# A decoder layer whose engine queues come from a list schedule: seven passes in place of one

## The chip, the core and the metric

One core of a Trainium2 chip runs the whole program. The metric is the device time of one execution in microseconds (us), as the median of repeated runs. TensorE is called PE here, VectorE DVE, ScalarE ACT, GpSimd POOL, and SP is the engine that issues most of the transfers.

## The reference, cut to what matters

The input is x of 4 sequences (batches) of 512 tokens by 512 features, and a context of 4 x 512 x 256.

```python
x = x + _L0_attn_ref(_layernorm(x), ...)                # latent attention, one head of 64
x = x + _L0_xattn_ref(ctx_1024, _layernorm(x), ...)     # state-space scan over the context, gated by x
x = x + _L0_ffn_ref(_layernorm(x), ...)                 # 32 experts, 4 for each token, and a shared one

# in _L0_xattn_ref: 512 channels, 16 states each, 512 tokens one after the other
dA = jnp.exp(d[..., None] * A)
state = state * dA + (d * u)[..., None] * b[:, None, :]
y = jnp.einsum('bdn,bn->bd', state, c)
```

## The kernel before

The program has two blocks. The first (the function decoder_layer) does everything but the experts, the second (expert_block) the 32 experts, one after the other, whose results are added to the output by an indirect transfer each. The second begins when every queue of the first has ended.

In the first block the recurrence is cut into 64 steps for each batch: 4 groups of 128 channels times 16 states, so 256 steps in all. A step is six jobs: POOL multiplies the input (`scan_in`, L711), ACT makes the decay (`decay`, L910), DVE runs the 512 tokens (`scan`, L1223), PE spreads C over the partitions (`c_bcast`, L1425), DVE multiplies with it (`times_c`, L1232), and PE sums over the states (`state_sum`, L1434). The buffers between them let `scan_in` run three steps ahead of `scan` and `decay` two; `times_c` may be three ahead of `state_sum`.

All else is split into jobs too, and a job is a name, a batch and a number. The front of a batch makes what its steps need: `conv` (L953), `u_gate` (L958), `x_proj` (PE), `x_copy` (ACT), `split` (L970 to L979), `dt_proj` (PE), `dt_exp` (ACT, its last line is L808), `e_round` (L986), `e_rest` (POOL, L657), `ln` (ACT, L812), `log1p` (POOL, L662), `dt` (L990) and `dtu` (L996). The first step of a batch needs the first `dtu`, and `ln` waits for all four `e_rest`. The attention of a batch ends with `attn_out` (PE, L1359) and `x1` (DVE, L1077), after `x_bias` (POOL, L691). The gate is `g_norm` and `g_tanh` (ACT, L877), `g_mul` (L1081), `g_T` (PE, L1297), `y_gate` (L1087) and `y_add` (L1095). The routing is `route` and `slots` (L1110 to L1197), then 16 `scatter` (POOL, L699), and the shared expert is `ffn_gate`, `ffn_up` (PE, L1401), `ffn_tanh`, `ffn_silu` (L1202), `ffn_h` (L1211), `ffn_down` (PE, L1414), `ffn_add` (L1215) and `store` (SP, L602).

The order of all jobs on each of the five queues is fixed when the program is built. `schedule` places one job after another with a table of costs (`COST`) and of latencies (`LANDS`, `HANDOFF`, `OWN`): at each turn it takes, on each engine, the jobs that could start first (within 0.05), and among them one by rules: on DVE other work goes ahead of a step as long as a budget (`side`) lasts, and within either kind the one with the earliest `due` goes first, then the one with the most work behind it (`tall`). Three PSUM banks are handed out on the way (`GENERAL`), and the same assignment is built into the program. Each engine then runs its jobs in that order and waits at semaphores; an operation that waits holds all that stand behind it on its engine. The costs are a plan alone: no instruction depends on them but by its place.

Of the kernel before, what the change touches and what calls it, by code (L numbers as in the profile page):

```python
# [24 lines left out]
B, T, D = 4, 512, 512  # L25
TT = T // P
# [4 lines left out]
E, TOPK, G, CAP = 32, 4, 4, 128  # L31
# [58 lines left out]
ENGINE = {task: engine for engine in COST for task in COST[engine]}  # L90
# [8 lines left out]
LOOP = ("c_bcast", "state_sum", "decay", "scan", "times_c", "scan_in")  # L99
SIDE_PER_STEP, SIDE_MOST = 1.25, 2.5  # L100
GENERAL = (5, 6, 7)

READER = {
    "in_proj": "u_copy", "x_proj": "x_copy", "dt_proj": "dt_exp", "b_bcast": "b_copy",
# [154 lines left out]
def cost(job):  # L259
    return COST[ENGINE[job[0]]][job[0]]  # L260


def schedule():

    after = jobs()
    then = {j: [] for j in after}
    for j, wanted in after.items():
        for w in wanted:
            then[w].append(j)
    left = {j: len(w) for j, w in after.items()}  # L270
    tall, ready = {}, [j for j in after if left[j] == 0]
    line = []
# [43 lines left out]
    while any(pending.values()):  # L316
        best = None
        for engine, waiting in pending.items():
            if not waiting:
                continue  # L320
            starts = []
            for j in waiting:
                start = max(can[j], free[engine])
                if j[0] in READER:
                    start = max(start, min(bank_free.values()))
                if j[0] in SHARES_PORT:
                    start = max(start, port["pool"])
                if engine == "pool":
                    start = max(start, port["dve"])
                starts.append((start, j))  # L330
            first = min(s for s, _ in starts)
            if first == float("inf"):
                continue
            now = [(s, j) for s, j in starts if s <= first + 0.05]
            loop = [x for x in now if x[1][0] in LOOP]
            others = [x for x in now if x[1][0] not in LOOP]
            if engine == "dve" and loop and others and side <= 0:
                others = []
            if engine == "dve" and others:
                loop = []  # L340
            if loop:
                others = []
            start, j = max(loop or others, key=lambda x: (-due(x[1]), tall[x[1]], x[1]))
            if best is None or start < best[0]:
                best = (start, engine, j)
        assert best, "no bank comes free"
        start, engine, j = best
        pending[engine].remove(j)
        order[engine].append(j)
        ended = start + cost(j)  # L350
        free[engine] = ended
        issued[j] = ended
        if engine == "pool":
            port["pool"] = ended
        if j[0] in SHARES_PORT:
            port["dve"] = ended
        ends[j] = ended + LANDS.get(j[0], 0.0)
        if engine == "dve":
            if j[0] == "scan":
                side = min(side + SIDE_PER_STEP, SIDE_MOST)  # L360
            elif j[0] != "times_c":
                side -= cost(j)
        if j[0] in READER:
            bank = min((g for g in GENERAL if bank_free[g] <= start), key=lambda g: bank_free[g])
            bank_of[j], bank_before[j] = bank, bank_user.get(bank)
            bank_user[bank], bank_free[bank] = j, float("inf")
        for opened in closes.get(j, []):
            bank_free[bank_of[opened]] = ends[j] + HANDOFF
        for n in then[j]:
            left[n] -= 1  # L370
            if left[n] == 0:
                admit(n)
# [1356 lines left out]
```

## Time and profile before

| what | before |
|---|---|
| median of 3 runs | 1169.62 us (1164.85 to 1171.13) |
| the profiled execution | 1164.07 us |
| its span, first to last instruction | 1161.5 us |
| busy: PE, DVE, ACT, POOL | 893.7, 818.7, 445.8, 556.9 us |
| mean granted clock of TensorE | 0.809 of full speed |

The profiled execution is one run, 0.5% under the median. Busy is the time in which an engine worked on an instruction; the rest of the span it waited or had nothing to do. The span falls into four stretches: the front of batch 0 up to the first step (0 to 63.5 us), the 256 steps with all that stands between them (to 843.7 us), what is left of the first block (to about 918 us), and the experts.

### The profile page before, as it was taken

The numbers are of one execution on the slowest core, as the hardware profiler recorded it, in microseconds if no ns is written. First come the engines' busy times: TensorE is split into PE (matmuls) and PEld (weight loads), VectorE is DVE, ScalarE is ACT, GpSimd is POOL, SyncE is SP. The second block draws the span as 40 slices with busy tenths as digits, with TensorE's granted clock in tenths as the row PEclk, the third lists the DMA queues.
The fourth block names the chain that finished last, engine by engine and source line by source line (L and its number), as shares of the span: only waits on it lengthen the run. The fifth ranks groups of instructions, "written<-read, shape, count | busy, mean of one in ns | idle before, by whom it ended". The sixth has DMA issues, their size and how long they took to land. (4 is left out here: it accounts for less than half of the span.)

```text
span 1161.5 us, 11670 instructions
## 1 busy us (share of the span) xinstructions
PE 893.7 (77%) x3258; PEld 494.7 (43%) x3258; DVE 818.7 (70%) x1481; ACT 445.8 (38%) x757; POOL 556.9 (48%) x514
## 2 busy tenths in 40 slices
PE   4575888767897577688678758997869698898892
PEld 1144633444554244554345246553444243443341
DVE  5399967999999969899899389999945132222231
ACT  2764437543643364444334653542320021121120
POOL 5486523864554975844376474553733111222222
PEclk8676658756889887879789865889879898999997
DMA  6530000000001203000011300001183579888943
GB/s 232 215 129 19 18 19 19 1 1 1 1 18 37 76 26 117 19 1 19 19 43 45 103 10 1 1 19 36 41 315 135 195 246 316 285 294 282 299 84 45
DMA packets 35709, 109.86 MB, mean 95 GB/s; under 512 B 7200, under 2 KB 7904, under 8 KB 31552
## 3 DMA queue, kind: packets, MB, share of 16 engines
q1 hardware_dynamic: 25920, 97.79, 23.0%
q0 software_dynamic: 9728, 11.37, 5.5%
q8 instruction: 25, 0.41, 0.1%
q14 instruction: 36, 0.29, 0.1%
HBM read 84.67 MB, written 38.80 MB: 106 GB/s over the span
## 5 line engine op out<-in xcount | busy, mean ns | idle before, releaser
L711 POOL TENSOR_TENSOR ex_w<-ex_w 128x512 f32<-128x512 f32 x256 | 335.6, 1321 | 254.8 <-DVE ex_w L1223 248.0
L1223 DVE TENSOR_TENSOR_SCAN ex_w<-bank,ex_w 128x512 f32<-128x512 f32 x256 | 306.4, 1213 | 6.2 <-ACT bank L910 3.6
L910 ACT ACTIVATE bank<-ex_w,a_neg 128x512 f32<-128x512 f32 x256 | 176.3, 690 | 265.9 <-DVE ex_w L1223 263.9
L1434 PE MATMUL bank<-cf,ex_w 128*128 128x128 f32 x1024 | 191.0, 323 | 1.3 <-DVE ex_w L1232 1.3
L1425 PE MATMUL bank<-bc_parts,cb 96*128 96x512 bf16 x256 | 120.1, 472 | 76.5 <-DVE ex_w L1232 76.0
L1434 PEld LDWEIGHTS bank<-cf,ex_w 128*128 128x128 f32 x1024 | 160.5, 171 | 38.6 <-issue 20.0
L1232 DVE TENSOR_TENSOR ex_w<-ex_w,bank 128x512 f32<-128x512 f32 x256 | 164.0, 675 | 12.3 <-PE bank L1434 8.6
L1650 POOL DMA_INDIRECT out<-ex_out,ex_token x32 | 49.6, 1550 | 199.9 <-DVE ex_token L1623 177.2
L1401 PE MATMUL bank<-xT,shw 128*128 128x512 f32 x256 | 127.7, 643 | 6.7 <-DVE fth L1202 5.4
L1547 PE MATMUL ex_bank<-ex_w,ex_rowsT 128*128 128x512 f32 x256 | 126.8, 620 | 1.5 <-ACT ex_rowsT L1589 1.5
L1425 PEld LDWEIGHTS bank<-bc_parts,cb 96*128 96x128 bf16 x256 | 28.5, 111 | 140.1 <-DVE ex_w L1232 128.3
L1623 DVE CAST ex_token<-ex_rows 128x1 uint32<-128x1 f32 x32 | 4.9, 152 | 115.9 <-DMA out<-ex_out,ex_token 115.9
L699 POOL DMA_INDIRECT rows_dram<-rowx,slot_i x64 | 65.1, 1018 | 44.4 <-DVE slot_i L1197 28.3
L1401 PEld LDWEIGHTS bank<-xT,shw 128*128 128x128 f32 x256 | 50.2, 207 | 57.5 <-issue 49.7
L1547 PEld LDWEIGHTS ex_bank<-ex_w,ex_rowsT 128*128 128x128 f32 x256 | 48.0, 198 | 50.0 <-issue 50.0
L1414 PE MATMUL bank<-shw,turn_c 128*128 128x512 f32 x128 | 63.3, 632 | 3.0 <-issue 2.0
L1572 PE MATMUL ex_bank<-ex_w,ex_hT 128*128 128x512 f32 x128 | 60.9, 598 | 0.5 <-ACT ex_hT L1601 0.5
L1293 PE MATMUL bank<-bc_parts,cb 96*128 96x512 bf16 x64 | 32.0, 555 | 33.8 <-ACT ex_w L817 23.6
L1601 ACT COPY ex_hT<-ex_bank 128x256 f32<-128x256 f32 x32 | 12.0, 374 | 119.0 <-PE ex_bank L1562 119.0
L953 DVE SCALAR_TENSOR_TENSOR ex_w<-upad,chn_w,ex_w 128x512 f32<-128x512 f32 x48 | 47.2, 984 | 9.1 <-ACT ex_w L763 8.3
L1275 PE MATMUL bank<-xr,inw 128*128 128x512 f32 x64 | 34.2, 679 | 7.5 <-DMA cb<-const_b 7.0
L1414 PEld LDWEIGHTS bank<-shw,turn_c 128*128 128x128 f32 x128 | 24.1, 200 | 28.0 <-issue 25.5
(173 smaller groups left out, 1204.1 us busy)
## 6 DMA issues: line engine op xcount, KB each, us to landing
ex_w<-expert_w SPq DMA_DIRECT2D x32, 1536.0 KB, 8.7
shw<-shared_w SPq DMA_DIRECT2D x24, 512.0 KB, 3.9
rows_dram<-rowx SPq DMA_DIRECT2D x1, 8448.0 KB, 24.8
ex_rows<-rows_dram SPq DMA_DIRECT2D x32, 264.0 KB, 3.6
base<-x_in SPq DMA_DIRECT2D x4, 1024.0 KB, 6.5
xr<-x_in SPq DMA_DIRECT2D x16, 256.0 KB, 2.8
out<-base SPq DMA_DIRECT2D x16, 256.0 KB, 2.0
xr<-ctx_t SPq DMA_DIRECT2D x4, 512.0 KB, 3.2
```

The source lines that it names most:

```text
L699: nc.gpsimd.indirect_dma_start(out=rows_dram, out_offset=bass.IndirectOffsetOnAxis(ap=slot_i[:, j:j + 1], axis=0), in_=rowx[:, j // TOPK, ...
L711: nc.gpsimd.tensor_tensor(scan_in[:, k % N_DBU, :], dtu[:, c, :], b_all[:, n, :], ALU.mult).then_inc(S["scan_in"], 1)
L910: nc.scalar.activation(decay_ps[k % N_DA][:, :], dt_of(b, c), ACT.Exp, scale=a_neg[:, c, n:n + 1]).then_inc(S["decay"], 1)
L1223: V.tensor_tensor_scan(state[:, k % N_H, :], decay_ps[k % N_DA][:, :], scan_in[:, k % N_DBU, :], 0.0, ALU.mult, ALU.add).then_inc(S["scan" ...
L1232: V.tensor_tensor(state_c[:, k % N_HC, :], state[:, k % N_H, :], cb_ps[k % N_CB][:, :], ALU.mult).then_inc(S["times_c"], 1)
L1401: last = MM(ps[:, :], shw[:, f % 2, which, k * P:(k + 1) * P], xT[:, k, :], start=(k == 0), stop=(k == KD - 1))
L1414: last = MM(ps[:, :], hT[:, f, t * P:(t + 1) * P], sh_down[:, f * D:(f + 1) * D], start=(f == 0), stop=(f == KF - 1))
L1425: MM(cb_ps[k % N_CB][:, :], pick[:, NS + n:NS + n + 1].to_broadcast([96, P]), bc_parts[:, b % 2, :], start=True, stop=True).then_inc(S["c_ ...
L1434: ins = MM(y_ps[:, t * P:(t + 1) * P], src[:, t * P:(t + 1) * P], ident, start=first and t == 0, stop=last and t == TT - 1, is_transpose=True)
L1547: last = MM(hid_ps[j % N_X][:, :], rowsT[:, j % N_X, k * P:(k + 1) * P], wts[:, j, k * F2:(k + 1) * F2], start=(k == 0), stop=(k == KD - 1))
L1572: last = MM(down_ps[j % N_X][:, :], hT[:, j % N_X, k * P:(k + 1) * P], wts[:, j, KD * F2 + k * D:KD * F2 + (k + 1) * D], start=(k == 0), s ...
L1650: nc.gpsimd.indirect_dma_start(out=out, out_offset=bass.IndirectOffsetOnAxis(ap=tok[:, j % N_R:j % N_R + 1], axis=0), in_=ob[:, j % N_O, : ...
```

## The change

`schedule` keeps its pass as the first of seven (it is now the function `place` with no rank). Then six times: `latest_starts` plans the same jobs backwards, from the last to the first, with the ends of the trial before as the tie-break, which gives each job the latest time at which it may start; and `place` plans forwards again, now taking among the jobs that could start first the one whose latest start is the earliest. With a rank, `due`, `tall` and the budget `side` play no part. The trial whose last `scatter` of the last batch ends first by the plan's own costs is kept. No job, wait, buffer or cost is changed. In the changed program all lines from decoder_layer on are 60 higher (`dt`, L990, is L1050 there).

```diff
+JUSTIFIED = 6
...
+def latest_starts(after, then, ended):
+
+    left = {j: len(n) for j, n in then.items()}
+    back, free = {}, {engine: 0.0 for engine in COST}
+    can, pending = {}, {engine: [] for engine in COST}
+
+    def admit(j):
+        can[j] = max([back[n] + cost(n) + lag(j, n) for n in then[j]], default=LANDS.get(j[0], 0.0))
+        pending[ENGINE[j[0]]].append(j)
...
+            starts = [(max(can[j], free[engine]), j) for j in waiting]
+            first = min(s for s, _ in starts)
+            start, j = min((x for x in starts if x[0] <= first + 0.05), key=lambda x: (-ended[x[1]], x[1]))
...
+    return {j: -back[j] - cost(j) for j in after}
...
 def schedule():
...
+    best = trial = place(after, then, None)
+    for _ in range(JUSTIFIED):
+        ended = {j: e - LANDS.get(j[0], 0.0) for j, e in trial[3].items()}
+        trial = place(after, then, latest_starts(after, then, ended))
+        if trial is None:
+            break
+        best = min(best, trial, key=lambda s: s[3][("scatter", B - 1, TT * TOPK - 1)])
+    return best
+
+
+def place(after, then, rank):
...
             now = [(s, j) for s, j in starts if s <= first + 0.05]
+            if rank:
+                start, j = min(now, key=lambda x: (rank[x[1]], x[1]))
+                if best is None or start < best[0]:
+                    best = (start, engine, j)
+                continue
```

What this does to the queues is seen at three places. The first is DVE at the front of batch 2, some twelve steps before batch 1's last: the end of `split`, then `e_round` (turn_b<-ex_w), `y_gate` (bank<-ybuf,bank) and `y_add` (base<-base,bank of 128x4x128); a step is L1223 and L1232. Before:

```order
L979 TENSOR_TENSOR bc_parts<-ex_w 32x512
L1081 SCALAR_TENSOR_TENSOR ex_w<-ex_w,gx 128x512
L986 TENSOR_SCALAR turn_b<-ex_w 128x512 x4
L1087 SCALAR_TENSOR_TENSOR bank<-ybuf,bank 128x512
L1095 TENSOR_TENSOR base<-base,bank 128x4x128
L1081 SCALAR_TENSOR_TENSOR ex_w<-ex_w,gx 128x512
L1232 TENSOR_TENSOR ex_w<-ex_w,bank 128x512
L1223 SCALAR_TENSOR_TENSOR ex_w<-bank,ex_w 128x512
```

After the change the same place reads:

```order
L1039 TENSOR_TENSOR bc_parts<-ex_w 32x512
L1275 TENSOR_TENSOR base<-base,bank 128x512
L1147 SCALAR_TENSOR_TENSOR bank<-ybuf,bank 128x512
L1155 TENSOR_TENSOR base<-base,bank 128x4x128
L1046 TENSOR_SCALAR turn_b<-ex_w 128x512 x2
L1292 TENSOR_TENSOR ex_w<-ex_w,bank 128x512 x2
L1283 SCALAR_TENSOR_TENSOR ex_w<-bank,ex_w 128x512 x2
L1292 TENSOR_TENSOR ex_w<-ex_w,bank 128x512 x2
L1283 SCALAR_TENSOR_TENSOR ex_w<-bank,ex_w 128x512 x2
L1292 TENSOR_TENSOR ex_w<-ex_w,bank 128x512
L1046 TENSOR_SCALAR turn_b<-ex_w 128x512 x2
```

Two of the four `e_round` have moved four steps on, the first two now have an `ffn_add` (L1275), a `y_gate` and a `y_add` ahead of them, and the `g_mul` (L1081) that stood there has gone elsewhere.

The second place is DVE at the attention of batch 2, where `x1` (base<-bank,prec,base) takes up what `attn_out` leaves. Before, steps stand between the four:

```order
L1077 SCALAR_TENSOR_TENSOR base<-bank,prec,base 128x512
L1223 SCALAR_TENSOR_TENSOR ex_w<-bank,ex_w 128x512
L1004 BN_STATS st<-base 128x6
L1077 SCALAR_TENSOR_TENSOR base<-bank,prec,base 128x512
L1011 BN_AGGR mv<-st 128x2
L1232 TENSOR_TENSOR ex_w<-ex_w,bank 128x512 x2
L1223 SCALAR_TENSOR_TENSOR ex_w<-bank,ex_w 128x512
L1077 SCALAR_TENSOR_TENSOR base<-bank,prec,base 128x512
L1004 BN_STATS st<-base 128x6
L1223 SCALAR_TENSOR_TENSOR ex_w<-bank,ex_w 128x512
L1077 SCALAR_TENSOR_TENSOR base<-bank,prec,base 128x512
```

After the change it reads so:

```order
L1013 SCALAR_TENSOR_TENSOR ex_w<-upad,chn_w,ex_w 128x512
L1137 SCALAR_TENSOR_TENSOR base<-bank,prec,base 128x512
L1203 MAX_INDEX ti<-t,kept 128x8 x4
L1064 BN_STATS st<-base 128x6
L1205 CAST eif<-ti 128x16
L1137 SCALAR_TENSOR_TENSOR base<-bank,prec,base 128x512
L1071 BN_AGGR mv<-st 128x2
L1064 BN_STATS st<-base 128x6
L1137 SCALAR_TENSOR_TENSOR base<-bank,prec,base 128x512
L1071 BN_AGGR mv<-st 128x2
L1137 SCALAR_TENSOR_TENSOR base<-bank,prec,base 128x512
L1064 BN_STATS st<-base 128x6 x2
```

No step is left among them: 69 jobs of DVE, the softmax, the routing of batch 1 and the last `split` with them, stand in one stretch between step 36 and step 37 of batch 2, where 22 stood before.

The third place is the change from batch 2 to batch 3. On DVE `split`, `ffn_add` (L1215), `e_round`, `dt` (ex_w<-ex_w,turn_b) and `dtu` stood in a row before:

```order
L1232 TENSOR_TENSOR ex_w<-ex_w,bank 128x512 x2
L970 CAST bc_parts<-xd 32x512
L974 TENSOR_TENSOR ex_w<-xd,bc_parts 32x512
L976 CAST bc_parts<-ex_w 32x512
L977 CAST ex_w<-ex_w 32x512
L979 TENSOR_TENSOR bc_parts<-ex_w 32x512
L1215 TENSOR_TENSOR base<-base,bank 128x512 x2
L986 TENSOR_SCALAR turn_b<-ex_w 128x512 x4
L990 SCALAR_TENSOR_TENSOR ex_w<-ex_w,turn_b 128x512 x2
L996 SCALAR_TENSOR_TENSOR ex_w<-ex_w 128x512 x2
```

Now `split` is 27 steps earlier, the first two `e_round` 11 steps, and between the last two and `dt` there is the last step of batch 2:

```order
L1046 TENSOR_SCALAR turn_b<-ex_w 128x512 x2
L1283 SCALAR_TENSOR_TENSOR ex_w<-bank,ex_w 128x512
L1275 TENSOR_TENSOR base<-base,bank 128x512
L1292 TENSOR_TENSOR ex_w<-ex_w,bank 128x512 x2
L1275 TENSOR_TENSOR base<-base,bank 128x512 x2
L1050 SCALAR_TENSOR_TENSOR ex_w<-ex_w,turn_b 128x512 x2
L1056 SCALAR_TENSOR_TENSOR ex_w<-ex_w 128x512 x2
```

On POOL, at the same place, `e_rest` (L657), `x_bias` (L691) and `log1p` (L662) stood so before, behind a small job of batch 3's first normalization:

```order
L652 TENSOR_TENSOR rs<-rs,mhalf 128x1
L653 TENSOR_TENSOR nb<-nb,rs 128x1
L657 TENSOR_TENSOR turn_b<-ex_w,turn_b 128x512 x4
L691 TENSOR_TENSOR base<-base,tokb 128x512 x4
L662 TENSOR_TENSOR turn_b<-ex_w,turn_b 128x512 x2
L711 TENSOR_TENSOR ex_w<-ex_w 128x512 x5
```

After the change:

```order
L712 TENSOR_TENSOR rs<-rs,mhalf 128x1
L713 TENSOR_TENSOR nb<-nb,rs 128x1
L759 DMA rows_dram<-rowx,slot_i 4096x528
L717 TENSOR_TENSOR turn_b<-ex_w,turn_b 128x512 x2
L722 TENSOR_TENSOR turn_b<-ex_w,turn_b 128x512 x2
L771 TENSOR_TENSOR ex_w<-ex_w 128x512 x6
```

The four `x_bias` have left the place between `e_rest` and `log1p` (they stand at steps 13 to 21 of batch 3), and one `scatter` (L759) has come ahead of the last two `e_rest`.

## Rows read from the trace of the kernel before

**Rows 1.** Busy time by stretch: start:end, length, each engine, PE clock, DMA share.

```profile
0.00:63.50 63.50, 32.96 (x71) 11.52 (x71) 30.16 (x43) 34.22 (x55) 31.27 (x42) 0.73 0.65 237
63.50:843.70 780.20, 605.41 (x2431) 358.97 (x2432) 697.53 (x1143) 359.70 (x592) 452.79 (x415) 0.78 0.09 29
843.70:922.00 78.30, 58.39 (x185) 30.49 (x183) 30.00 (x109) 8.91 (x15) 23.24 (x26) 0.85 0.64 236
922.00:1162.00 240.00, 196.96 (x573) 93.70 (x572) 60.97 (x189) 42.98 (x96) 49.61 (x32) 0.92 0.73 225
```

**Rows 2.** Groups of DVE instructions: busy us, mean ns, idle before and releasers.

```profile
L1223 DVE TENSOR_TENSOR_SCAN ex_w<-bank,ex_w 128x512 f32<-128x512 f32 x256 | 306.4, 1213 | 6.2 <-ACT bank L910 3.6 <-POOL ex_w L711 1.2
L1232 DVE TENSOR_TENSOR ex_w<-ex_w,bank 128x512 f32<-128x512 f32 x256 | 164.0, 675 | 12.3 <-PE bank L1434 8.6 <-issue 3.1 <-DVE ex_w L1223 0.4
```

**Rows 3.** DVE alone in four stretches: length, busy, PE clock.

```profile
131.00:200.00 69.00, 48.94 (x84) 0.60 0.02 8
400.00:480.00 80.00, 64.59 (x82) 0.78 0.17 58
560.00:620.00 60.00, 51.26 (x82) 0.83 0.15 45
640.00:680.00 40.00, 16.73 (x26) 0.74 0.24 82
```

**Rows 4.** DVE's waits in 131 to 200: total, times, longest.

```profile
DVE base L1077 <- PE bank L1359: 6.3, 4, 2.5
DVE ex_w L1081 <- ACT ex_w L877: 3.9, 1, 3.9
DVE bc_parts L970 <- ACT xd L795: 2.8, 1, 2.8
...
DVE ex_w L953 <- ACT ex_w L763: 1.4, 1, 1.4
```

**Rows 5.** DVE's waits in 400 to 480.

```profile
DVE turn_b L986 <- ACT ex_w L808: 5.5, 4, 1.4
DVE bank L1087 <- PE bank L1297: 4.5, 2, 3.5
DVE ex_w L1223 <- ACT bank L910: 1.8, 1, 1.8
```

**Rows 6.** DVE's waits in 560 to 620.

```profile
DVE ex_w L1232 <- PE bank L1434: 4.6, 2, 2.9
```

**Rows 7.** DVE's waits in 640 to 680.

```profile
DVE ex_w L990 <- POOL turn_b L662: 10.3, 1, 10.3
DVE turn_b L986 <- ACT ex_w L808: 5.2, 3, 2.4
DVE bc_parts L970 <- ACT xd L795: 5.0, 1, 5.0
```

**Rows 8.** POOL by time, 658 to 671: start, us, instruction, idle before it.

```profile
662.74 4.94 POOL L691 TENSOR_TENSOR base<-base,tokb 128x512 f32<-128x512 f32 x4 [2.74 <-DMA base<-x_in]
667.64 2.48 POOL L662 TENSOR_TENSOR turn_b<-ex_w,turn_b 128x512 f32<-128x512 f32 x2
```

**Rows 9.** ACT by time at the same place.

```profile
661.93 1.91 ACT L812 ACTIVATE ex_w<-ex_w 128x2048 f32<-128x2048 f32 x1
```

**Rows 10.** Busy time and PE clock at the attention of batch 0.

```profile
131.00:160.00 29.00, 24.83 (x63) 12.43 (x64) 24.70 (x45) 12.88 (x28) 12.58 (x16) 0.50 0.00 1
```

**Rows 11.** The source line of attn_out: min, median and max in ns.

```profile
L1359 PE MATMUL bank<-wout,turn_b x32: 589/693/1219, 156.6 to 748.7; 64*128 64x512 f32 x32
```

**Rows 12.** The first block's end by time, PE, POOL, DVE and SP in turn.

```profile
862.74 4.87 PE L1376 MATMUL bank<-gw,xT 128*128 128x32 f32 x32 [0.84 <-ACT xT L835]
...
904.89 0.97 POOL L699 DMA_INDIRECT rows_dram<-rowx,slot_i  x1 [0.30 <-issue]
...
912.70 0.69 DVE L1215 TENSOR_TENSOR base<-base,bank 128x512 f32<-128x512 f32 x1 [1.03 <-PE bank L1414]
...
917.37 0.34 SPq L1512 DMA_DIRECT2D ex_cid<-const_f  x1
```

More of the change, by code:

```diff
@@ L260, in cost, with lag @@
     return COST[ENGINE[job[0]]][job[0]]
+def lag(w, j):
+    if w[0] == j[0]:
+        return 0.0
+    return LANDS.get(w[0], 0.0) + (OWN if ENGINE[w[0]] == ENGINE[j[0]] else HANDOFF)
+def latest_starts(after, then, ended):
[5 more added lines that the diff above has]
+        pending[ENGINE[j[0]]].append(j)
+    for j in after:
+        if left[j] == 0:
+            admit(j)
+    while any(pending.values()):
+        best = None
+        for engine, waiting in pending.items():
+            if not waiting:
+                continue
[4 more added lines that the diff above has]
+                best = (start, engine, j)
+        start, engine, j = best
+        pending[engine].remove(j)
+        back[j] = start
+        free[engine] = start + cost(j)
+        for w in after[j]:
+            left[w] -= 1
+            if left[w] == 0:
+                admit(w)
+    return {j: -back[j] - cost(j) for j in after}
 def schedule():
@@ L334, in schedule @@
             now = [(s, j) for s, j in starts if s <= first + 0.05]
+            if rank:
+                start, j = min(now, key=lambda x: (rank[x[1]], x[1]))
+                if best is None or start < best[0]:
+                    best = (start, engine, j)
+                continue
             loop = [x for x in now if x[1][0] in LOOP]
@@ L345, in schedule @@
                 best = (start, engine, j)
-        assert best, "no bank comes free"
+        if best is None:
+            assert rank, "no bank comes free"
+            return None
         start, engine, j = best
```

## The prediction

> **What bounds the kernel now.** I read the span by stretches first [rows 1]. The 256 steps with all that stands between them take 780.2 us, and DVE is busy for 697.5 of these; no other engine comes near (PE 605.4, POOL 452.8, ACT 359.7). So two thirds of the time are DVE's own work, in one queue, and what can be won there by another order is what DVE idles: 780.2 - 697.5 = 82.7 us. The steps themselves are dense: `scan` takes 1.213 us and `times_c` 0.675, and before all 256 pairs DVE idled 6.2 and 12.3 us [rows 2].
>
> Next I asked where the 82.7 us lie. DVE's busy time in four stretches [rows 3] gives 69.0 - 48.9 = 20.1, 80.0 - 64.6 = 15.4, 60.0 - 51.3 = 8.7 and 40.0 - 16.7 = 23.3 us, 67.5 together, four fifths of it in a third of the time. In each of them the queue of DVE has a run of jobs without a step, and a job in it waits for another engine while a step, which could run, stands behind it.
>
> The other stretches come after. Before the first step both orders of DVE are the same row for row. After the last step comes a chain that ends the first block, and then 240 us of experts [rows 1], whose program isn't touched.
>
> **The change part by part.** Nothing is added or removed: every engine has the same instructions. What changes is which of DVE's waits have work in front of them, so I take the four stretches one by one.
>
> *131 to 200 us, attention and gate of batch 0, front of batch 1.* Before, 41 jobs stand in one run without a step. DVE waits 6.3 us in four `x1` for `attn_out`, 3.9 in `g_mul` for `g_tanh`, 2.8 in `split` for `x_copy`, and 1.4 in a `conv` [rows 4]. In the new order the run is cut: a step stands behind the first `x1`, two more behind the last, and two before the first `e_round`. The chain `x1`, reciprocal root on POOL, `g_norm`, `g_tanh` and that of `x_proj` to `split` now run beside these steps, whose pair is 1.89 us [rows 2], so I drop 3.9 + 2.8 + 1.4 = 8.1. The four `x1` keep their 6.3: they wait for a serial chain on PE, ACT and PE that the order doesn't shorten, and nothing new stands in front of them. Bounds: 0, if the chains come later by as much, and 20, if all goes. I take **-8**.
>
> *400 to 480 us, front of batch 2.* Before, DVE runs the four `e_round` at ACT's pace, 1.4 us of wait each, 5.5 together, and then 3.5 of the 4.5 in `y_gate`, which waits for a `g_T` that PE has behind other work [rows 5]. In the new order the first two `e_round` have three operations in front, some 0.7 each (as `times_c`, [rows 2]), so 2.1 of cover against two waits of 1.4 and the `dt_exp` they start from: I leave 1.5. The other two come four steps later and find their input ready. `g_T` now stands ahead on PE. So of 5.5 + 4.5 = 10.0 some 2.5 stay (1.5 and the other `y_gate`), a gain of 7.5; the 1.8 of the decay behind `ln` stays, and of the small waits that make up the rest of 15.4 I count half as gone, 1.5 to 2. At the end of batch 1 a statistic of an x tile now stands in front of `dt`, and that tile's load is queued on SP behind two loads of the shared weights; by the order it comes about in time, 0 to 3 us late, and I count nothing. **-9**; bounds -3 and -13.
>
> *560 to 620 us, and the long run of batch 2.* Here the change costs something. The attention of batch 2, which had steps between its jobs, is now in a run of 69 jobs between steps 36 and 37, with the routing of batch 1 and the front of batch 3 in between. DVE's wait for `state_sum` there, 4.6 us [rows 6], behind the shared expert on PE, stays in kind. The run costs what its handoffs cost. Below: the other work in the run covers them except for the last `x1`s, some 5 us. Above: it waits as the run of batch 0 did, 20.1 of 69 us [rows 3], on some 60 us: 17. What decides is PE. At the attention of batch 0 it was granted half of full speed, though busy for 24.8 of 29 us [rows 10], and an `attn_out` matmul takes 589 ns at one level (2.4 GHz) and 1219 at the other (1.2 GHz) [rows 11]. I take the middle, 11, against the 8.7 of before with a little at either side of it: **+3**; bounds -4 and +9.
>
> A page speaks to this. The Trainium skill (TensorE: Matmul & The Clock Gate, What's actually happening) says that the slow clock is the default and that sustained activity of PE releases it; by that a run full of matmuls should go at full speed, and the run would cost its lower bound. The rows of batch 0 do not agree, PE was busy and slow. By the page the sum below would be 6 us less.
>
> *640 to 680 us, from batch 2 to batch 3.* The largest item. Before, `split` waits 5.0 us for `x_copy`, three `e_round` 5.2 us for `dt_exp`, and `dt` 10.3 us for `log1p` [rows 7]. The first two go: `split` is 27 steps earlier and `e_round` spread over eleven steps. In the third, `ln` ended at 661.93 + 1.91 = 663.84 [rows 9], but `log1p` began at 667.64, since POOL had begun four `x_bias` at 662.74 [rows 8]: 3.8 us of the 10.3 are theirs, and they are gone from there. The other 6.5 are the chain `e_rest`, `ln`, `log1p`, now with a `scan` (1.2), two `times_c` (1.35) and three `ffn_add` (0.7 each) in front of `dt`, 4.6 us, so 1.9 stay. On POOL a `scatter` (0.97 busy, [rows 12]) and a root come ahead of the last two `e_rest`, which I count as 2, and the `ffn_add` and `ffn_silu` that fill the gaps wait for PE themselves, 3. So 23.3 becomes 1.9 + 2 + 3 = 6.9: **-16**; bounds -8 and -21.
>
> *The rest of the steps.* In batch 3 the attention is packed closer (a run of 13 and one of 14 jobs); bounds 0 and +6, by a wait of the size of those in [rows 4]: **+2**. Also DVE operations with two inputs in SBUF beside POOL's take longer in places; the order shifts which, and I count nothing, with 5 us either way.
>
> *After the last step.* PE now has half of an `ffn_gate` ahead of the `logits` (4.87 us, [rows 12]), so routing and the last 16 `scatter` come later by that half, 2 to 4 us. Its cover: the last `scatter` is issued at 904.89, the last `ffn_add` runs at 912.70, and the second block's first transfer comes at 917.37 [rows 12]; the shared expert's chain is the longer by some 5 us once the scatter has landed, and its matmuls are the same. **0**; bounds 0 and +4, if that cover is gone. Four operations that stood before the last step now stand behind it, and take as long there. The experts' loads start from the same job of the tail, so their 240 us move as they are: **0**, bounds -3 and +3.
>
> The sum: -8 - 9 + 3 - 16 + 2 = -28 us. Against the profiled execution, 1164.07 us (span 1161.5 and 2.6 around it), that is 1136; against the median of 1169.62, which lies 5.5 above that execution, 1142. I forecast **1139 us**.
>
> **The rivals.** *Slower: the runs wait as they did.* By the mean durations of the jobs (an estimate of mine), runs of over 4 us of other work between two steps hold 80 us before and 139 us after. The four stretches idled 67.5 us, nearly all in such runs; if each us in a run costs the same idle as then, the new order idles 67.5 x 139 / 80 = 117, some 50 us more, and the time is 1219. It decides at 67.5 / 139 = 0.49 us of idle for each us in a run; by my terms it comes to about 40 / 139 = 0.29. Against it speaks that the waits of before have named causes ([rows 5, 7]) and those that I could follow are covered in the new order. Chance 0.09.
>
> *The run of batch 2 and others like it eat most of it.* The upper bounds of the third and fifth terms (+9, +6), with 131 to 200 winning nothing and the last two gains at -7 and -13, give -5: 1165 against the median. With these terms not quite at their bounds it is -15: 1155. Chance of this case, from -5 to -15: 0.18.
>
> *All of it works, and PE runs fast in the long run.* -13 in the first stretch and the lower bounds of the next three, -13 - 4 - 21, make -51, 1119. Chance 0.12. The rule of the Trainium skill that is named above would push the time this way.
>
> *The plan does not help: the kept trial is the first one.* Then the time is the same. The order shows that it is another trial, so this has no chance.
>
> **How the numbers follow.** The forecast's own case, a gain of 16 to 42 us, has 0.61, the rivals 0.12, 0.18 and 0.09. Half a per cent, 5.8 us, is about what a measurement of this kernel can tell. The forecast, the large gain and a little under half of the 0.18 lie beyond it: faster 0.80. Within it is the other part of that case: same 0.11. The slower rival's 0.09 stays. The range reaches from 1118 (a gain of 52) to 1164 (a gain of 6), and leaves out some 0.17 at its ends.
>
> **What would show it.** Right: in the new profile DVE's wait for `log1p` (in `dt`) falls from 10.3 to under 4, that of `split` and `e_round` from 10.2 to under 3 at the change from batch 2 to 3; the steps' stretch shortens by about 28 us, with DVE's busy time in it unchanged; the stretch from the last step to the second block, and the experts, keep their length within 4 us. Wrong: DVE idles over 17 us between steps 36 and 37 of batch 2 with PE at half speed; `dt` waits again behind POOL; the last `scatter` lands after the last `store`, so that the tail grows; or DVE's busy time grows by more than 5 us.

## The result and the profile after

The changed kernel took 1118.45 us (median of 4 runs, 1115.40 to 1121.14), the kernel before 1167.95 beside it on the same chip: a ratio of 0.9575, 95% interval 0.9537 to 0.9613. Two later sets of runs had it again, at 1123.83 us (0.9635, 0.9568 to 0.9702) and 1124.20 (0.9593, 0.9535 to 0.9650). So the change gains 43 to 50 us, where 1139 was forecast, a gain of about 30. The first time lies 0.45 us inside the forecast's range (1118 to 1164), the two later ones 6 us. The profiled execution took 1118.33 us, with a span of 1115.8.

The busy time by stretch, cut at the same jobs as in [rows 1]:

```profile
0.00:63.10 63.10, 31.79 (x69) 11.19 (x69) 30.13 (x42) 33.90 (x54) 31.47 (x42) 0.73 0.65 236
63.10:793.80 730.70, 581.68 (x2425) 350.76 (x2426) 684.48 (x1140) 357.24 (x593) 449.19 (x415) 0.80 0.09 30
793.80:876.00 82.20, 63.76 (x191) 32.16 (x190) 31.21 (x111) 8.92 (x15) 23.97 (x27) 0.85 0.61 229
876.00:1116.00 240.00, 195.55 (x576) 92.27 (x575) 60.26 (x191) 43.02 (x96) 49.35 (x32) 0.93 0.72 226
```

The steps' stretch is shorter by 49.5 us, and this has two parts: DVE idles 730.7 - 684.5 = 46.2 in place of 82.7, and DVE is busy for 684.5 in place of 697.5. The second part the prediction did not have. The stretch behind the steps is 4 us longer, the experts are as before.

Next come DVE's busy time in the four stretches of the terms. The cuts are starts of the same steps in both kernels (28 to 48 of batch 0; 44 of batch 1 to 8 of batch 2; from there to 50; 58 of batch 2 to 4 of batch 3). Before:

```profile
126.00:215.28 89.28, 69.06 (x108) 0.64 0.06 18
385.42:468.78 83.36, 70.58 (x90) 0.80 0.20 70
468.78:601.65 132.87, 119.72 (x235) 0.81 0.06 17
628.52:681.95 53.43, 30.16 (x43) 0.81 0.20 68
```

After:

```profile
122.56:200.88 78.32, 66.52 (x106) 0.69 0.04 14
368.65:455.28 86.63, 76.01 (x103) 0.82 0.21 73
455.28:590.10 134.82, 122.37 (x245) 0.76 0.06 18
613.77:641.42 27.65, 25.89 (x35) 0.94 0.37 127
```

Length less busy time is DVE's idle time. It stands here for three executions of the changed kernel, the last two from the experiments:

| part | predicted | before, idle | after | again | again2 |
|---|---|---|---|---|---|
| 1st: attention of batch 0 | -8 | 20.2 | 11.8 | 10.0 | 9.7 |
| 2nd: front of batch 2 | -9 | 12.8 | 10.6 | 8.8 | 5.5 |
| 3rd: long run of batch 2 | +3 | 13.2 | 12.4 | 13.8 | 16.0 |
| 4th: batch 2 to batch 3 | -16 | 23.3 | 1.8 | 2.0 | 2.3 |
| rest of the steps | +2 | 13.2 | 9.6 | 13.2 | 13.7 |
| DVE's busy time in the steps | 0 | (busy 696.4) | 683.3 | 685.5 | 685.8 |
| last `scan` to the second block | 0 | (long 74.9) | 79.3 | 76.3 | 76.8 |

DVE's waits after, in the second stretch ([rows 5] before) and in the fourth ([rows 7]):

```profile
DVE ex_w L1292 <- PE bank L1494: 6.4, 1, 6.4
...
DVE base L1275 <- PE bank L1474: 1.2, 1, 1.2
```

The waits of `e_round`, `split` and `dt` are gone from both, or under 1 us. But in the second a `times_c` (L1292) now waits 6.4 us for a `state_sum` (L1494), which stands on PE behind `x_proj`, `dt_proj` and an `ffn_down`. Why PE is late there is seen in its own rows. First the busy time in the 10 us ahead of `x_proj` and during it (PE first, its granted clock behind the five engines), before:

```profile
366.25:376.25 10.00, 7.35 (x29) 3.58 (x27) 9.76 (x21) 2.59 (x4) 3.81 (x3) 1.00 0.10 38
376.25:379.87 3.62, 3.62 (x9) 1.06 (x10) 3.62 (x5) 0.69 (x1) 2.36 (x2) 1.00 0.00 0
```

and `x_proj` there, by time:

```profile
376.25 3.62 PE L1282 MATMUL bank<-ex_w,xpw 128*64 128x512 f32 x8 [1.51 <-DVE ex_w L958]
```

And after:

```profile
371.36:381.36 10.00, 3.99 (x22) 2.46 (x20) 10.00 (x13) 4.06 (x6) 7.07 (x6) 0.77 0.15 49
381.36:387.81 6.45, 6.45 (x9) 1.72 (x9) 6.25 (x14) 0.09 (x1) 3.07 (x4) 0.56 0.11 43
```

and

```profile
381.36 6.45 PE L1342 MATMUL bank<-ex_w,xpw 128*64 128x512 f32 x8 [1.53 <-DVE fth L1262]
```

In the 10 us ahead of `x_proj` PE was busy for 7.35 before and is for 3.99 after; the granted clock there fell from full speed to 0.77, and during `x_proj` it is 0.56, so the same eight matmuls took 6.45 us in place of 3.62, much of the way from the 2.4 to the 1.2 GHz level. `x_proj` also waits for something else than before. It waited for its own input (`u_gate`, L958); now it waits for a PSUM bank that `ffn_silu` on DVE (L1262) has yet to read. With the order the change hands out the three banks anew, and 163 of the 290 uses have another bank, so that waits for banks do change.

The size of the new wait is not the order's alone. The later executions of the same program have 5.4 us (again) and 2.1 us (again2) there, with `x_proj` at 5.76 and 5.41 us. The `ffn_down` ahead of the `state_sum` took 3.78 us where the wait was 6.4 or 5.4, and 1.98 where it was 2.1.

The end of the first block, DVE, POOL, DVE and SP in turn ([rows 12] before):

```profile
800.20 0.70 DVE L1147 SCALAR_TENSOR_TENSOR bank<-ybuf,bank 128x512 f32<-128x512 f32 x1 [3.36 <-PE bank L1357]
...
859.55 0.97 POOL L759 DMA_INDIRECT rows_dram<-rowx,slot_i  x1 [0.31 <-issue]
...
866.53 0.69 DVE L1275 TENSOR_TENSOR base<-base,bank 128x512 f32<-128x512 f32 x1 [1.03 <-PE bank L1474]
...
871.87 0.34 SPq L1572 DMA_DIRECT2D ex_cid<-const_f  x1
```

As before, the second block comes some 5 us behind the last `ffn_add` and 12 behind the last `scatter`. A `y_gate` waits 3.4 us for a `g_T` that PE has behind the shared expert.

### The profile page after: what moved, and what is told of

Read it like the earlier page. It is cut to its first block and busy times, and to the rows that moved or that the text cites. A ratio compares the mean times of both kernels' runs of the same rounds, so it can differ in the third digit from the quotient of the medians.

```text
span 1115.8 us, 11670 instructions
## 1 busy us (share of the span) xinstructions
PE 872.8 (78%) x3258; PEld 486.4 (44%) x3258; DVE 806.1 (72%) x1481; ACT 443.1 (40%) x757; POOL 554.0 (50%) x514
## 5 line engine op out<-in xcount | busy, mean ns | idle before, releaser
L771 POOL TENSOR_TENSOR ex_w<-ex_w 128x512 f32<-128x512 f32 x256 | 332.1, 1314 | 213.2 <-DVE ex_w L1283 192.8
L1494 PE MATMUL bank<-cf,ex_w 128*128 128x128 f32 x1024 | 184.1, 313 | 3.5 <-DVE ex_w L1292 3.5
L1485 PE MATMUL bank<-bc_parts,cb 96*128 96x512 bf16 x256 | 114.8, 451 | 90.9 <-DVE ex_w L1292 90.8
L1494 PEld LDWEIGHTS bank<-cf,ex_w 128*128 128x128 f32 x1024 | 153.2, 165 | 48.2 <-issue 28.0
L1292 DVE TENSOR_TENSOR ex_w<-ex_w,bank 128x512 f32<-128x512 f32 x256 | 164.6, 675 | 9.1 <-PE bank L1494 8.8
L759 POOL DMA_INDIRECT rows_dram<-rowx,slot_i x64 | 64.3, 1005 | 53.4 <-DVE slot_i L1257 38.2
L1607 PEld LDWEIGHTS ex_bank<-ex_w,ex_rowsT 128*128 128x128 f32 x256 | 47.7, 197 | 49.9 <-issue 49.9
L1353 PE MATMUL bank<-bc_parts,cb 96*128 96x512 bf16 x64 | 28.6, 495 | 15.1 <-ACT ex_w L877 10.7
L877 ACT COPY ex_w<-bank 128x512 f32<-128x512 f32 x64 | 34.6, 596 | 14.1 <-PE bank L1353 14.0
```

The source lines that it names most:

```text
L759: nc.gpsimd.indirect_dma_start(out=rows_dram, out_offset=bass.IndirectOffsetOnAxis(ap=slot_i[:, j:j + 1], axis=0), in_=rowx[:, j // TOPK, ...
L771: nc.gpsimd.tensor_tensor(scan_in[:, k % N_DBU, :], dtu[:, c, :], b_all[:, n, :], ALU.mult).then_inc(S["scan_in"], 1)
L1292: V.tensor_tensor(state_c[:, k % N_HC, :], state[:, k % N_H, :], cb_ps[k % N_CB][:, :], ALU.mult).then_inc(S["times_c"], 1)
L1485: MM(cb_ps[k % N_CB][:, :], pick[:, NS + n:NS + n + 1].to_broadcast([96, P]), bc_parts[:, b % 2, :], start=True, stop=True).then_inc(S["c_ ...
L1494: ins = MM(y_ps[:, t * P:(t + 1) * P], src[:, t * P:(t + 1) * P], ident, start=first and t == 0, stop=last and t == TT - 1, is_transpose=True)
L1607: last = MM(hid_ps[j % N_X][:, :], rowsT[:, j % N_X, k * P:(k + 1) * P], wts[:, j, k * F2:(k + 1) * F2], start=(k == 0), stop=(k == KD - 1))
```

## The experiments

All edits but the first are made on the changed kernel. Gains are worked out from the ratio to the kernel before on the same chip. `ahead(engine, jobs, job)` is a helper of the experiments that puts jobs ahead of another in an engine's queue; L is the last batch.

**The four `x_bias` alone (e1_xbias).** On the kernel before:

```diff
+_pool = ORDER["pool"]
+for _t in range(TT):
+    _pool.remove(("x_bias", B - 1, _t))
+    _pool.insert(_pool.index(("scan_in", B - 1, 8 + 2 * _t)) + 1, ("x_bias", B - 1, _t))
```

> The kernel before, with only the four x_bias of batch 3 moved on POOL from in front of log1p to behind the 9th, 11th, 13th and 15th scan_in of batch 3. Theory of the prediction: 3.8 of the 10.3 us of dt's wait are theirs, so dt's wait falls to 6.5 and the steps' stretch by 3.8, the time by 3.8 (0.3%). Rival: the x_bias only filled time in which log1p would have waited anyway, dt still waits 9 to 10.3 and the time stays within 1 us. Second rival: what is saved at dt comes back at the scan_in that now have an x_bias between them (1.27 us each on POOL): dt's wait falls, and scan waits for scan_in by 2 to 4 us in batch 3.

1163.63 us, ratio 0.9973 (0.9931 to 1.0014). DVE's wait in `dt`:

```profile
DVE ex_w L995 <- POOL turn_b L667: 6.6, 1, 6.6
```

10.3 became 6.6, so 3.7 us were those of the `x_bias`. The fourth stretch falls from 53.4 to 49.9 us, all the steps from 779.0 to 776.7: a part of it comes back later. The time itself is too small a difference to tell.

**The rank on DVE alone, and on all but DVE (x_dve, x_rest).** In `place`, with `engine != "dve"` in the second:

```diff
-            if rank:
+            if rank and engine == "dve":
```

The plan is made anew with the edit, so all five queues come out other than in either kernel: these runs divide the rule, not the two sets of queues.

> The changed schedule with the rank used on DVE alone; the other engines keep the old rules. Theory of the prediction (what counts is what DVE has in front of its waits): most of the gain, 30 to 45 of the 49.5 us. Rival, the plan: the planner's own last scatter is at 913.9 against 919.1 before and 885.2 after, so 5 of 34 planned us; times the 1.3 that the chip gave for the full change, 7 us.

1153.61 us, ratio 0.9891 (0.9808 to 0.9973), a gain of 13 us. The waits that stood at the change from batch 2 to 3 are gone, but another is in their place, in 610 to 680 us:

```profile
DVE base L1275 <- PE bank L1474: 18.4, 4, 11.9
```

`ffn_add`, which DVE's order has ahead of other work, waits for an `ffn_down` that PE has late. The theory expected 30 to 45 us and the plan 7: a rank on DVE alone does not carry the gain.

> The changed schedule with the rank used on PE, ACT, POOL and SP; DVE keeps the old rules (due, the most work behind, the budget). Theory of the prediction: DVE's runs between steps are as before, so under 15 us of gain. Rival, the plan: the planner's own last scatter is at 896.5, 22.6 of 34 planned us; times 1.3 that is 30 us of gain, by inputs that come earlier to the same waits of DVE.

1146.18 us, ratio 0.9807 (0.9724 to 0.9890), a gain of 23 us. Its profiled execution (1155.68 us, above its median) shows something else, the busy time of the steps' stretch:

```profile
64.14:832.86 768.72, 600.51 (x2439) 358.81 (x2440) 706.47 (x1146) 357.58 (x594) 458.42 (x420) 0.78 0.10 31
```

DVE idles 62.2 us, 20 less than before, but is busy for 706.5, 10 more. The gain lies between the theory's under 15 and the plan's 30. The two runs gain 13 and 23 us, each known to within 10, the whole 43 to 50; whether the parts add up to the whole is not settled.

**The first trial in place of the best of six (e3_one).**

```diff
-JUSTIFIED = 6
+JUSTIFIED = 1
```

> One backward and one forward pass in place of six pairs: the planner's own last scatter is at 897.1 against 885.2 for the kept trial. By the plan the chip gives 22 x 1.3 = 29 us of gain, 20 less than the full change. Rival: trials are as good as one another on the chip, since the plan's differences of 4 to 12 us are smaller than its errors at single waits (6.4 us at one times_c of the changed kernel): then 40 to 55 us.

1139.32 us, ratio 0.9768 (0.9683 to 0.9852), a gain of 27 us: the plan's ranking holds, the trials are not as good as one another.

**A rank without the backward pass (e2_tall).** The rank is the longest chain behind a job, in one pass that is always taken:

```diff
-        trial = place(after, then, latest_starts(after, then, ended))
+        trial = place(after, then, plain_rank(after, then))
...
-        best = min(best, trial, key=lambda s: s[3][("scatter", B - 1, TT * TOPK - 1)])
+        best = trial
```

> One forward pass ranked by the longest chain of work behind a job alone: no backward plan with engines as resources, no due times, no budget. The planner's own last scatter is at 903.1, 16 under before. By the plan 14 to 21 us of gain, 1146 to 1153. Rival: dropping the hand-made rules is all that the change does, the backward pass adds nothing: within 10 us of the changed kernel, 1115 to 1130. Second rival, from the prediction: its runs of 56 and 51 jobs without a step cost what they hold, and it is no faster than before.

1170.89 us, ratio 0.9993 (0.9958 to 1.0028): no gain, and the plan's 16 us are wrong. In the profiled execution (1177.05 us, the slowest of the ten) the steps' stretch has 767.0 us (779.0 before), but from the last `scan` to the second block it is 92.2 (74.9 before). Behind the last step DVE waits for the routing's first input:

```profile
DVE score L1184 <- ACT score L971: 30.7, 1, 30.7
```

Why that input is late is seen under `found`. In the steps alone the plain rank gains 12 us where the change gains 46 to 50. So dropping the hand-made rules is not what the change lives on.

**The changed kernel once more (again, again2).**

> The changed kernel itself, as the measure for the others of this call: 1115 to 1121 us.

> The changed kernel itself, as the measure for the others of this call: 1115 to 1127 us.

1123.83 and 1124.20 us; the first is a little above the 1115 to 1121 that was expected of it, the second within its 1115 to 1127. Their idle times are in the table above.

**POOL kept busy in the long run (p1_port).**

```diff
                 for task, b, i in ORDER["pool"]:
                     tasks[task](b, i)
+                    for _ in range({("scan_in", 2, 39): 14, ("ln0_rstd", 3, 1): 4}.get((task, b, i), 0)):
+                        settle(nc.gpsimd.tensor_tensor(bias_out, bias_out, one[:, :].to_broadcast([P, D]), ALU.mult))
```

> The changed kernel, with 18 more products of 128x512 on POOL (a constant times one, in place): 14 behind scan_in 39 of batch 2 and 4 behind batch 3's second root, both inside DVE's run of 69 jobs, where POOL idles. They delay no job of POOL by more than about a us. Theory of the port: DVE's operations beside them that take longer beside POOL (the first reduction of route 219 ns there, 1298 beside POOL; conv 745 and 1202; the last of slots 175 and 1274) stretch, DVE's durations in the run grow by 4 to 8 us and the time by 2 to 6, the rest falling into waits of x1. Rival: those operations are slow for another reason (the clock, their inputs) and only happened to lie beside POOL: their durations stay within 1 us, the time too.

1121.50 us, ratio 0.9615 (0.9551 to 0.9679). The same jobs of DVE, two `conv` and the beginning of the routing, in the changed kernel:

```profile
525.29 2.55 DVE L1013 SCALAR_TENSOR_TENSOR ex_w<-upad,chn_w,ex_w 128x512 f32<-128x512 f32 x2
527.75 0.22 DVE L1170 TENSOR_SCALAR score<-score 128x128 f32<-128x128 f32 x1
528.01 0.29 DVE L1172 TENSOR_TENSOR score_b<-score,tokb 128x128 f32<-128x128 f32 x1
```

And with POOL's products beside them, DVE first and then POOL:

```profile
521.76 3.20 DVE L1017 SCALAR_TENSOR_TENSOR ex_w<-upad,chn_w,ex_w 128x512 f32<-128x512 f32 x2
524.94 0.99 DVE L1174 TENSOR_SCALAR score<-score 128x128 f32<-128x128 f32 x1
525.97 1.15 DVE L1176 TENSOR_TENSOR score_b<-score,tokb 128x128 f32<-128x128 f32 x1
...
522.93 16.79 POOL L781 TENSOR_TENSOR tokb<-tokb,one 128x512 f32<-128x512 f32 x14
```

In the run of 69 jobs DVE is busy for 40.5 us in place of 33.9 to 34.0 (in the rows below DVE's is the third figure behind the length), some 6.5 more: it is POOL beside them that stretches its jobs. The Trainium skill (SBUF — State Buffer, SBUF: two separate sides) says that a DVE operation with two inputs in SBUF, or in a mode that uses two ports, shares a pair of ports with GpSimd under an exclusive lock, and that whoever comes second waits for the other's whole instruction. The rows agree: none of these grew by more than one product of POOL, 16.79 / 14 = 1.2 us. The durations are as the theory of the port had them and against its rival. The time shows no growth, but its interval is too wide to tell 2 us. The steps' stretch, 730.2 us, lies among the changed kernel's 729.5 to 733.3. What became of the 6.5 us is looked for in the run itself, the busy time from step 36 to 37 of batch 2, in the changed kernel:

```profile
523.51:567.83 44.32, 43.45 (x133) 22.17 (x133) 33.87 (x125) 16.72 (x36) 10.89 (x17) 0.69 0.05 14
```

in its two repeats (again, which ran beside p1_port, and again2):

```profile
523.61:569.25 45.64, 44.77 (x133) 22.67 (x133) 33.85 (x125) 16.71 (x36) 10.79 (x17) 0.67 0.04 14
520.05:568.05 48.00, 47.13 (x143) 24.92 (x143) 34.01 (x124) 16.70 (x36) 10.77 (x17) 0.66 0.05 13
```

and with POOL's products:

```profile
519.99:569.27 49.28, 47.26 (x136) 25.04 (x136) 40.46 (x124) 16.79 (x36) 30.80 (x35) 0.64 0.04 13
```

PE is busy in all but 1 to 2 us of the run, at 0.64 to 0.69 of its clock, while DVE idles 9 to 14. The length goes with PE's clock: 44.3 us at 0.69, 45.6 at 0.67, 48.0 at 0.66 and 49.3 at 0.64 make 31 to 32 us at full speed each (an estimate, the length times the granted clock). So these rows speak for PE as what sets the length of this run. What the 6.5 us on DVE cost depends on the repeat taken beside them. Against again the run is 3.6 us longer, against again2, whose stretch ahead of the run is as short as p1_port's, 1.3, and 5.2 us go into DVE's idle time (14.0 - 8.8).

**The new wait of `times_c` (f1_sums, f4_early).** In f1_sums:

```diff
+ahead("pe", [("state_sum", 1, i) for i in (48, 49, 50)], ("ffn_down_lo", 0, 1))
```

> The changed kernel, with three state_sum of batch 1 (steps 48 to 50) moved on PE ahead of one ffn_down of batch 0. There times_c waits 6.4 us for them, the new wait that ate the gain at the front of batch 2. Theory: PE's order makes the wait; y_copy, on which the first of them depends, ends at 397.3 and the last dt_proj at 398.1, so they run from 398.1 in place of 401.6 and the wait falls by 3.5, the steps' stretch by 2 to 3.5. Rival: what is late is the chain in front (x_proj, 6.4 us at the low clock, and dt_proj), the ffn_down only stands in for it: under 1 us.

1124.77 us, ratio 0.9628 (0.9564 to 0.9693), as again beside it. The longest wait of `times_c` in 370 to 460 us is 2.8, where again has 5.4, but again2, without the edit, has 2.1:

```profile
DVE ex_w L1304 <- PE bank L1506: 3.0, 2, 2.8
```

In f4_early two more jobs go ahead, the `ffn_silu` that holds the bank and `x_proj`:

```diff
+ahead("dve", [("ffn_silu", 0, 3)], ("u_gate", 2, 3))
+ahead("pe", [("x_proj", 2, 0)], ("c_bcast", 1, 49))
```

> The changed kernel with three places at the front of batch 2 in another order: one ffn_silu of batch 0 ahead of batch 2's last u_gate on DVE (its bank is the one that x_proj waits for until 381.3), x_proj ahead of the next c_bcast on PE, and the three state_sum ahead of the ffn_down, as in the run before. Theory: the new wait of times_c (6.4, 5.4 and, with the state_sum moved, 4.0 in three runs) comes from PE having only 4 of 10 us of work in front of x_proj, at a granted clock of 0.7, and then x_proj at the low level, 6.45 us where 3.62 stood before. With x_proj 5 us earlier the wait falls below 1, DVE's idle time from step 44 of batch 1 to step 8 of batch 2 from 9 to 11 to 4 to 6, the time by 4 to 6. If PE then still takes over 5 us for x_proj, the order and not the clock is what helps. Rival: g_T behind ffn_add ties DVE and PE to each other there, and the wait moves to split or e_round: under 1.5 us.

1127.47 us, ratio 0.9627 (0.9594 to 0.9661): no gain over again2 beside it. `x_proj` begins at 378.1 in place of 381.4 to 382.0 in the changed kernel, so the bank, or its place on PE, did hold it back. It still takes 5.3 us, at a granted clock of 0.68, though PE was busy for 6.35 of the 10 us ahead and granted full speed there. The wait of `times_c` is 2.9, no less than again2's 2.1, so that neither edit shows what shortening it is worth. But from step 44 of batch 1 to step 50 of batch 2 the changed kernel takes 221.5, 222.3 and 221.3 us, f1_sums 220.4, f4_early 221.8 and p1_port 222.7, whether `times_c` waits 6.4 us or 2.1 and whether POOL works beside DVE or not: where the front was shorter, the run of 69 jobs was longer.

**The end of the first block (f2_tail).** The gate's jobs and two `ffn_add` go ahead of the last steps, and, with new banks for those behind:

```diff
+ahead("pe", [("state_sum", L, 63), ("g_T", L, 3)], ("ffn_down_lo", L - 1, 2))
...
+ahead("dve", [("y_gate", L, 2), ("y_add", L, 2)], ("scan", L, 57))
+ahead("dve", [("ffn_add", L - 1, 0), ("g_mul", L, 3)], ("scan", L, 59))
```

> The changed kernel, with the gate of batch 3's third and fourth channel group and the shared expert's first two sums moved ahead of the last steps, the last g_T ahead of the shared expert's last two ffn_down on PE, and the statistics behind y_add ahead of the last two ffn_add on DVE. Theory: the tail's growth of 4.4 us is y_gate's wait of 3.4 behind the ffn_down and the gate's jobs left for the end; from the last scan's start to the first ln2_T, 18.8 us now, it becomes 12 to 13.4, six jobs of 0.7 on DVE come ahead of the last step, so the time falls by 1.5 to 3. Rival: the shared expert's chain on PE is what ends last whatever stands ahead of it, and the six jobs lengthen the steps: 0 to +4.

1127.05 us, ratio 0.9671 (0.9597 to 0.9746), 3 us above again, which the intervals do not tell apart. The last step is 802.91; POOL, DVE and SP:

```profile
860.34 0.97 POOL L792 DMA_INDIRECT rows_dram<-rowx,slot_i  x1 [0.30 <-issue]
...
875.93 0.69 DVE L1308 TENSOR_TENSOR base<-base,bank 128x512 f32<-128x512 f32 x1 [1.03 <-PE bank L1507]
...
879.08 0.34 SPq L1605 DMA_DIRECT2D ex_cid<-const_f  x1
```

The last `scatter` is 57.4 us behind the last `scan` in place of 64.7 (again) and 67.0, the second block 76.2 in place of 76.3 and 79.3. So the rival's number holds: the shared expert ends the block, and with the jobs moved ahead the steps are 5.8 us longer than in again. But the edit met another limit in the tail. PE waits there for the shared expert's third load of weights, which no profiled execution of the changed kernel does:

```profile
844.99 15.18 PE L1494 MATMUL bank<-xT,shw 128*128 128x512 f32 x30 [6.31 <-DMA shw<-shared_w]
```

SP issued it at 829.76, behind the first six loads of experts of 815.82; from these to 844.99 the DMA engines are busy for 0.98 of the time, and half of all loads of the shared weights land within 3.9 us. In the changed kernel the six go out at 804.89 and the third load at 830.62, just behind the time that they fill (0.99 up to 830). So the edit brought the shared expert to a load that was not there yet, and what the gate's jobs alone are worth is not shown.

**A schedule that plans better still (found).** The queues are written out, as a longer search left them.

> The program of the changed kernel with another order of the queues, found by some thousand more pairs of a backward and a forward pass with random shifts of the tie-break by task and batch; the planner's own last scatter is at 866.7, against 885.2 for the change and 919.1 before. By the plan (the runs so far gave 0.9 to 1.3 us for each planned us, one gave 2.5): 17 to 24 us faster than the change, 1097 to 1105. Rival: the search fits the plan's errors, which know nothing of PE's clock (a planned x_proj has 3.6 us), and runs of 32, 33 and 50 jobs without a step idle as those of before: less than 6 us faster than the change, 1112 or more.

1118.08 us, ratio 0.9550 (0.9515 to 0.9585), the lowest of the study by 0.4 us, 6 us under again2 beside it; the intervals overlap. That is at the rival's bound (less than 6 us) and far from the plan's 17 to 24. The steps' stretch and the end, as far as the second block:

```profile
62.44:776.88 714.44, 582.13 (x2407) 352.32 (x2407) 679.29 (x1136) 357.61 (x593) 457.23 (x420) 0.80 0.09 31
...
776.88:866.67 89.79, 67.16 (x206) 33.46 (x206) 34.20 (x113) 8.72 (x15) 18.36 (x21) 0.87 0.53 201
```

The steps are 15 to 19 us shorter than the changed kernel's, and 10 to 14 us of that are lost in the tail, 89.8 in place of 76.3 to 79.3. PE's rows show what stands in the tails of found and e2_tall, in this order: the shared expert's first matmul on the last batch waits for its weights.

```profile
818.37 10.93 PE L1524 MATMUL bank<-xT,shw 128*128 128x512 f32 x20 [15.86 <-DMA shw<-shared_w]
...
866.46 3.75 PE L1475 MATMUL bank<-xT,shw 128*128 128x512 f32 x4 [17.55 <-DMA shw<-shared_w]
```

SP has issued them behind the first six loads of experts, here in found:

```profile
788.08 3.07 SPq L538 DMA_DIRECT2D ex_w<-expert_w  x6
...
795.87 0.82 SPq L714 DMA_DIRECT2D shw<-shared_w  x2
```

and in the changed kernel ahead of them:

```profile
803.56 0.81 SPq L651 DMA_DIRECT2D shw<-shared_w  x2
...
804.89 3.70 SPq L475 DMA_DIRECT2D ex_w<-expert_w  x6
```

Only found and e2_tall have the experts' loads ahead of the shared expert's first two, and only there does PE wait so long. The DMA engines are busy for 0.96 and 1.00 of the time from these loads' issue to their matmul. The plan gives each load of the shared weights 4.5 us (`LANDS`), whatever else is loading. No run moves the experts' loads alone, so that they make the two tails long is read from the traces and not tried.

The plan's gain by its last `scatter` beside the chip's:

| kernel | x_dve | e2_tall | e3_one | x_rest | the change | found |
|---|---|---|---|---|---|---|
| planned gain | 5 | 16 | 22 | 23 | 34 | 52 |
| measured gain | 13 | 1 | 27 | 23 | 43 to 50 | 53 |

## Why the prediction was right, and where it was off

The direction held, and so did a part of the mechanism: DVE's waits with named causes went where the order put work in front of them. Of the 49.5 us by which the steps are shorter that is 36.5; the other 13.0 are DVE's busy time, which the prediction put at nothing and expected unchanged. The size was short by 12 to 19 us, and that the first time still lies in the range, by 0.45 us, is luck.

*First stretch, -8:* -8.4 to -10.5. The three chains are covered; four `x1` waits were to stay at 6.3, and 4.9 stayed.

*Fourth, -16:* -21.0 to -21.5. The 3.8 us of the `x_bias` are shown by the experiment (3.7). The step that was mis-sized is the rest left behind, 1.9 + 2 + 3 = 6.9; it measures 1.8 to 2.3, most of it one `ffn_add` that waits 1.2 for PE. The last step and the `ffn_add` cover the chain `e_rest`, `ln`, `log1p` whole.

*Second, -9:* -2.2, -4.0 and -7.3. That `e_round` and `y_gate` would lose their waits was right. The step that failed is that only DVE's old waits were followed, not what PE's new queue does to jobs that did not wait before: PE waits for a bank ahead of `x_proj`, has less to do in front of it, runs it at a lower granted clock, and has an `ffn_down` in front of three `state_sum`. How much that costs differs between executions of the same order, 6.4, 5.4 and 2.1 us of wait.

*Third, +3:* -0.8, +0.6 and +2.8. The run idles 44.3 - 33.9 = 10.4 us where 11 was taken, for the reason given, PE at a low clock. The rule of the Trainium skill (TensorE: Matmul & The Clock Gate, What's actually happening) that sustained activity releases the clock is again not what the rows show: PE was busy for 43.45 of 44.32 us and was granted 0.69. The second and third terms are not independent: their sum is -3.0, -3.4 and -4.5 (predicted -6), while each alone moves by 4 to 5 us from one execution to the next. Which comes first, that PE's clock falls further when the wait before is shorter (0.69 and 0.66 in the rows above) or something else, was not settled.

*The rest of the steps, +2:* -3.6, 0.0 and +0.5.

*DVE's busy time, 0 with 5 either way:* -13.1, -10.9 and -10.6, the largest miss: a term put at nothing without its rows being read. The prediction named the cause (operations with two inputs beside POOL's) and called its balance nothing. Some 2 us are jobs that moved behind the last `scan` (a `y_add`, a `g_mul` and two `ffn_add`, less a `times_c`). Of the rest three groups of instructions show the most, before:

```profile
L1054 DVE TENSOR_TENSOR ex_w<-ex_w 64x512 f32<-64x512 f32 x8 | 9.4, 1169 | 0.1
L1194 DVE TENSOR_TENSOR seen<-seen,chosen 128x32 bf16<-128x32 bf16 x16 | 6.1, 381 | 0.5
L1110 DVE TENSOR_SCALAR score<-score 128x128 f32<-128x128 f32 x4 | 4.1, 1030 | 12.8 <-ACT score L897 12.8
```

and after:

```profile
L1114 DVE TENSOR_TENSOR ex_w<-ex_w 64x512 f32<-64x512 f32 x8 | 7.3, 917 | 0.1
L1254 DVE TENSOR_TENSOR seen<-seen,chosen 128x32 bf16<-128x32 bf16 x16 | 3.9, 244 | 0.5
L1170 DVE TENSOR_SCALAR score<-score 128x128 f32<-128x128 f32 x4 | 0.9, 222 | 15.6 <-ACT score L957 15.6
```

These are 7.5 us of it, the most in one with a single input, the `TENSOR_SCALAR`. Before, for batch 0, it ended 0.1 us behind a product of POOL that had begun ahead of it:

```profile
331.64 1.63 POOL L711 TENSOR_TENSOR ex_w<-ex_w 128x512 f32<-128x512 f32 x1 [1.28 <-DVE ex_w L1223]
...
332.06 1.30 DVE L1110 TENSOR_SCALAR score<-score 128x128 f32<-128x128 f32 x1
```

In the long run no step feeds POOL (10.9 us busy of 44.3), so the routing that the new order puts there runs alone; p1_port put POOL back beside it and its operations grew again. Had it been counted by these rows, the sum would have been some 10 us lower. That this fall was worth its full size in time is not shown: inside the long run PE seems to set the pace. The planner's `port` holds the jobs of `SHARES_PORT` back while a job of POOL runs, so its order can favour places where POOL is still; whether it did so by rank or by chance was not tried.

*After the last step, 0 to +4:* +4.4, +1.4 and +1.9. It is the shared expert that ends the block, as the prediction said: f2_tail brought the last `scatter` forward by 7 to 10 us against the last `scan`, and the block ended no sooner than in again. Whether the waiting `y_gate` makes the growth stays open, since f2_tail's shared expert waited 6.3 us for a load. That the experts' loads can hold it up is in none of the prediction's terms.

The slower rival (0.49 us of idle per us of run) fell: the run of batch 2 alone idled 10.4 of 44.3, and the whole steps 46 to 48. So did the one in which that run eats most of the gain: the third term is -0.8 to +2.8, not +9. The rival with the large gain forecast 1119 us, and the first time is 1118.45. But its condition failed, since PE did not run fast in the long run (0.66 to 0.69) and only the fourth of its four terms came true. The time agrees with it because DVE's busy time fell, which it did not count.

## What to carry to other kernels

When a scheduler's order changes, list the waits of the engine that bounds the kernel and ask of each what now stands in front of it, but do the same for the next engine's new queue: the new waits came from PE. Look at the queue that issues the loads too. A plan's own end time ranked most schedules rightly here. It missed where loads of the shared expert stood behind the experts', since the plan gives a load one latency. Ranking by another end would not have helped: by e2_tall's own plan the last `store` comes 18 us earlier than before (912.9 against 930.8). A single wait differed by 4 us between executions of one order, while the stretch of 221 us around it stayed within 1, so compare whole stretches between two jobs that both orders share, and not single waits.

## What was not expected of the hardware

Time lost to POOL shows as longer DVE instructions, not as idle time: the same `TENSOR_SCALAR` of 128x128 took 0.22 us alone and 0.99 beside POOL, and DVE's busy time in the steps ranged from 679 (found) to 706 us (x_rest) for work that differs by a few jobs at its end. So busy time is not a floor. And the eight matmuls of `x_proj` took 3.62 us before and 6.45, 5.76 and 5.41 in three executions of the new order, at granted clocks of 1.00, 0.56, 0.63 and 0.67.
